# A cross-attention kernel: the shared-bank pieces reordered, the Gram copy moved to GpSimd, and VectorE's four products of a unit made one product and one sum

## The edit

- The bank order has the query projection Q01 ahead of the second output half OUT1. ScalarE empties K_TRANSPOSED ahead of the exponentials of its slot and TILES01 behind them, and splits `x` later in slot 0.
- VectorE's evacuations of the bank and the image-prompt softmax come directly behind the row maximum, ahead of `y_times_p`.
- `y_times_p` is one multiplication of 2 x 232 = 464 columns into `yp` and then one sum over 116 columns for each of four rows, in place of four instructions that multiply and sum 116 columns each.
- The normalized image-prompt tokens are prepared once as a table (`ipnhi`, `ipnlo`), so that VG gives final values. `g_blocks` is then two plain copies, on GpSimd; before it was a copy and two multiplications on VectorE.
- The last product of the image-prompt softmax is two three-operand instructions of 80 columns; the product of mask and reciprocal (`fscale`) goes.
- GpSimd spreads the image-prompt keys in every batch, in place of copying them from a table, and begins `k_blocks` only after the image-prompt softmax of the pass.

```diff
--- before.py
+++ after.py
@@ -60,7 +60,7 @@
 NORMS = len(NORM_POSITIONS)
 Q01, Q2, K_ROWS, K_TRANSPOSED, VG, PIP, TILE2, TILES01, OUT0, OUT1 = range(10)
-PIECES = [(K_ROWS, 1), (K_TRANSPOSED, 1), (OUT1, -3), (Q01, 2), (PIP, -2), (TILE2, -2), (TILES01, -2),
+PIECES = [(K_ROWS, 1), (K_TRANSPOSED, 1), (Q01, 2), (OUT1, -3), (PIP, -2), (TILE2, -2), (TILES01, -2),
           (VG, 1), (OUT0, -2), (Q2, 2)]
 PASSES = range(-2, B + 3)
 BANK_ORDER = [(piece, b + off) for b in PASSES for piece, off in PIECES if 0 <= b + off < B]
...
@@ -613,9 +612,9 @@
                     last.then_inc(bank_free, 1)
                 elif piece == VG:
                     wait(act, y_mm, UNITS * (b - 1))
-                    wait(act, g_spread, b)
                     copy(rhs[par][:, 0, ZW:YW], sharedP[0:T, 0:T])
-                    copy(ip_products[:], sharedP[0:T, T:T_ALL])
+                    both = rhs[par][:].rearrange("p j x -> p (j x)")[:, 0:2 * YW].rearrange("p (r x) -> p r x", r=2)
+                    copy(both[:, :, 0:N_IP], sharedP[0:T, T:T_ALL].unsqueeze(1).broadcast_to([T, 2, N_IP]))
                     for r in range(2):
                         at = r * YW + ZW - DH
                         last = copy(rhs[par][:, :, at:at + DH],
...
@@ -646,7 +645,7 @@
                 act.wait_ge(c_in[b % 2], 16 * (b // 2 + 1))
                 if b:
                     act.wait_ge(*mm_of(VG, b - 1))
-                copy(chi, cT[b % 2][:]).then_inc(split_hi, 1)
+                copy(chi[:, :, 0:T], cT[b % 2][:, :, 0:T]).then_inc(split_hi, 1)
             def exp_unit(b, u):
...
@@ -687,20 +686,20 @@
                 nc.scalar.activation(fexp[:], fsh[:], ACT.Exp).then_inc(fexp_done, 1)
             split_wq()
-            BEFORE_EXP = (PIP, TILE2, TILES01)
+            BEFORE_EXP = (K_TRANSPOSED, PIP, TILE2)
             for b in PASSES:
                 for s in range(UNITS):
                     piece, off = PIECES[s]
                     if piece in BEFORE_EXP:
                         bank_piece(piece, b + off)
-                    if s == 0:
-                        split_x(b + 2)
                     exp_unit(*unit(b, s + 1))
                     if s % HALF == HALF - 1:
                         max_rows(b, s // HALF)
                     if piece not in BEFORE_EXP:
                         bank_piece(piece, b + off)
+                    if s == 0:
+                        split_x(b + 2)
                     exp_transposed(*unit(b, s - 6))
                     if s == 1:
                         ip_exp(b - 2)
...
@@ -832,14 +829,14 @@
                 wait(dve, yp_done, UNITS * b + u)
                 if u in (0, FIRST[2]):
                     wait(dve, norm2c_done, NORMS * (b - 2) + 1 + FIRST.index(u) // 2)
-                for q in range(QB):
-                    for h in range(2):
-                        at = ZW + h * T
-                        i = q * H + 2 * PAIR_AT[u] + h
-                        last = v.scalar_tensor_tensor(yp[:, 2 * q + h, :], yP[u % 2][:, q, at:at + T], 1.0,
-                                                      prob[:, u, 2 * q + h, :], ALU.mult, ALU.mult,
-                                                      accum_out=norm2[b % 2][:, i:i + 1])
-                last.then_inc(yp_done, 1)
+                g_columns = slice(ZW, ZW + 2 * T)
+                v.tensor_tensor(yp[:].rearrange("p (q h) t -> p q (h t)", q=QB), yP[u % 2][:, :, g_columns],
+                                prob[:, u].rearrange("p (q h) t -> p q (h t)", q=QB), ALU.mult
+                                ).then_inc(yp_written, 1)
+                dve.wait_ge(yp_written, UNITS * b + u + 1)
+                pair = PAIR_AT[u]
+                v.tensor_reduce(norm2[b % 2][:].rearrange("p (q h) -> p q h", q=QB)[:, :, 2 * pair:2 * pair + 2],
+                                yp[:].rearrange("p (q h) t -> p q h t", q=QB), AX, ALU.add).then_inc(yp_done, 1)
             def evac_zlo(b, u):
                 if not is_unit(b, u):
...
@@ -849,23 +846,14 @@
                 z = yP[u % 2][:, :, 0:2 * (YW + T)].rearrange("p q (h x) -> p q h x", h=2)[:, :, :, 0:ZW]
                 v.tensor_copy(heads_of(zlo[b % 2], u), z).then_inc(zlo_done, 1)
-            def g_blocks(b):
-
-
-                if not is_batch(b):
-                    return
-                par = b % 2
-                dve.wait_ge(*free_of(VG, b))
-                v.tensor_copy(rhs[par][:, 1:, ZW:YW], rhs[par][:, 0:1, ZW:YW].broadcast_to(
-                    [T, PAIRS - 1, T]))
-                for r in range(2):
-                    at = r * YW
-                    last = v.tensor_tensor(
-                        rhs[par][:, :, at:at + N_IP],
-                        ip_products[:].unsqueeze(1).broadcast_to([T, PAIRS, N_IP]),
-                        ipinv[0:T, b * N_IP:(b + 1) * N_IP].unsqueeze(1).broadcast_to([T, PAIRS, N_IP]),
-                        ALU.mult)
-                last.then_inc(g_spread, 1)
+            def ip_table():
+
+                dve.wait_ge(ip_inv, 1)
+                v.tensor_tensor(ipT, ipT, ipinv.broadcast_to([P, KE, B * N_IP]), ALU.mult).then_inc(ip_tables, 1)
+                dve.wait_ge(ip_tables, 1)
+                v.tensor_copy(ipnhi[:], ipT).then_inc(ip_tables, 1)
+                dve.wait_ge(ip_tables, 2)
+                v.tensor_tensor(ipnlo[:], ipT, ipnhi[:].bitcast(f32), ALU.subtract).then_inc(ip_tables, 1)
             def split_x(b):
...
@@ -917,14 +905,15 @@
                 dve.wait_ge(fsum_done, b + 1)
                 v.reciprocal(frec[:], fsum[:]).then_inc(frec_done, 1)
                 dve.wait_ge(frec_done, b + 1)
-                v.tensor_tensor(fscale[:].rearrange("p (q h) -> p q h", q=QB),
-                                frec[:].rearrange("p (q h) -> p q h", q=QB),
-                                smask[:].unsqueeze(2).broadcast_to([P, QB, H]), ALU.mult).then_inc(fscale_done, 1)
-                dve.wait_ge(fscale_done, b + 1)
                 if b >= 2:
                     dve.wait_ge(*mm_of(PIP, b - 2))
-                v.tensor_tensor(pip[b % 2][:].rearrange("p q (h n) -> p (q h) n", n=N_IP), fexp[:],
-                                per_head(fscale), ALU.mult).then_inc(pip_done, 1)
+                for q in range(QB):
+                    heads = slice(q * H, (q + 1) * H)
+                    last = v.scalar_tensor_tensor(pip[b % 2][:, q].rearrange("p (h n) -> p h n", n=N_IP),
+                                                  fexp[:, heads], smask[:, q:q + 1],
+                                                  frec[:, heads].unsqueeze(2).broadcast_to([P, H, N_IP]),
+                                                  ALU.mult, ALU.mult)
+                last.then_inc(pip_done, 1)
             def low_pip(b):
...
@@ -967,11 +956,23 @@
             for b in PASSES:
                 for s in range(UNITS):
                     row_max(*unit(b, s + 1))
+                    if s == 2:
+                        ip_probs(b - 2)
                     if s in (3, 8):
                         max_high(b, s // HALF)
+                    if s == 4:
+                        low_pip(b - 2)
                     y_times_p(*unit(b, s - 8))
                     if s in (3, 8):
                         max_low(b, s // HALF)
+                    if s == 3:
+                        output(b - 3, 1)
+                    if s == 5:
+                        low_output(b - 2, TILE2)
+                    if s == 6:
+                        low_output(b - 2, TILES01)
+                    if s == 8:
+                        output(b - 2, 0)
                     evac_zlo(*unit(b, s - 8))
                     if s == 0:
                         ip_scores(b - 2)
...
@@ -981,25 +982,11 @@
                         split_wv_wo()
                         ip_norms()
                         set_max_columns()
-                    if s == 2:
-                        ip_probs(b - 2)
-                        output(b - 3, 1)
+                        ip_table()
                     if s == 3:
                         norms(b - 1, 0)
-                    if s == 4:
-                        low_pip(b - 2)
-                    if s == 5:
-                        low_output(b - 2, TILE2)
-                    if s == 6:
-                        low_output(b - 2, TILES01)
                     if s == 7:
                         norms(b - 1, 1)
-                    if s == 8:
-                        output(b - 2, 0)
-                    if s == 9:
-                        if b == -1:
-                            dve.wait_ge(ip_inv, 1)
-                        g_blocks(b + 1)
         @block.gpsimd
...
@@ -1035,13 +1022,31 @@
                 if not is_batch(b):
                     return
                 pool.wait_ge(split_hi, 2 * b + 2)
-                g.tensor_tensor(clo[:], cT[b % 2][:], chi.bitcast(f32), ALU.subtract).then_inc(context_low, 1)
+                text = slice(0, T)
```

(78 more changed lines are left out.)

## What the kernel has to compute

```python
q = heads(hidden_states @ W_q)
k_t = heads(text_ehs @ W_k)
v_t = heads(text_ehs @ W_v)
scores_t = einsum('bhsd,bhtd->bhst', q, k_t) * attn_scale
probs_t = softmax(scores_t, axis=-1)
text_out = einsum('bhst,bhtd->bhsd', probs_t, v_t)
k_ip = heads(ip_ehs @ W_k_ip)
v_ip = heads(ip_ehs @ W_v_ip)
attn_scores = einsum('bhsd,bhnd->bhsn', q, k_ip) * attn_scale
qsem = l2norm(einsum('bhst,bte->bhse', probs_t, text_ehs))
ip_n = l2norm(ip_ehs)
fused = attn_scores + 0.5 * einsum('bhse,bne->bhsn', qsem, ip_n)
probs_ip = softmax(fused, axis=-1) * spatial_mask[None, None, :, None]
ip_out = einsum('bhsn,bhnd->bhsd', probs_ip, v_ip)
out = (text_out + ip_out) @ W_out + b_out + residual
```

## Baseline

| | |
|---|---|
| time, median of 3 runs | 1049.06 us (1046.47 to 1049.39) |
| the profiled execution's own time | 1048.83 us |
| its span | 1047.0 us |
| TensorE busy (matmul) | 908.6 us, 87% |
| VectorE busy | 869.2 us, 83% |
| ScalarE busy | 752.8 us, 72% |
| GpSimd busy | 612.8 us, 59% |
| VectorE products `yp` (L839), 1280 of 116 columns | 277.5 us busy, mean 272 ns |
| reading their sums (L839), 1280 | 105.1 us busy, mean 82 ns |
| image-prompt softmax, last product `pip` (L926), 160 columns, in the stretch 496 to 560 us | mean 1395 ns |
| ScalarE idle before `sip` (L660), for the row maximum | 111.8 us |
| TensorE idle before the bank pieces of L401 that begin with `xhi`, for `y_both` (L957) | 36.7 us |

### One profiled run, no edit

The page is one execution under the profiler, slowest core; times in us unless marked ns, Lnnn a source line. Parts: engine busy times, 40 slices in busy tenths (PEclk is TensorE's granted clock), DMA queues, the critical chain, the costliest instruction groups (busy, mean ns, idle before and its releaser), DMA issues. The chain is left out here.

```text
span 1047.0 us, 24861 instructions
## 1 busy us (share of the span) xinstructions
PE 908.6 (87%) x6698; PEld 856.2 (82%) x6698; DVE 869.2 (83%) x4166; ACT 752.8 (72%) x2633; POOL 612.8 (59%) x553
## 2 busy tenths in 40 slices
PE   5588888889988888998888899888889988888995
PEld 4478888888888888888888888888888888888883
DVE  4668888888888888888888888888888888888883
ACT  3377777777777777777777777777778777777760
POOL 3436756656565665656566566666656666665351
PEclk9789999999999999999999999999999999999996
DMA  6434444434344443434444334454434444433310
GB/s 221 113 101 121 110 132 117 117 105 111 98 122 133 118 115 105 111 98 122 131 120 115 103 100 110 122 130 117 115 101 113 104 121 130 119 91 77 82 57 25
DMA packets 71258, 116.50 MB, mean 111 GB/s; under 512 B 15360, under 2 KB 45520, under 8 KB 71120
## 3 DMA queue, kind: packets, MB, share of 16 engines
q1 hardware_dynamic: 70592, 114.75, 41.0%
q10 hardware_dynamic: 528, 0.17, 0.1%
HBM read 41.79 MB, written 10.81 MB: 50 GB/s over the span
## 5 line engine op out<-in xcount | busy, mean ns | idle before, releaser
L663 ACT ACTIVATE prob<-scoresP,nm 128x116 f32<-128x116 f32 x1280 | 358.5, 381 | 0.0
L527 PE MATMUL yP<-rhs,probT 116*128 116x138 f32 x2560 | 354.1, 280 | 0.1
L527 PEld LDWEIGHTS yP<-rhs,probT 116*128 116x128 f32 x2560 | 324.4, 190 | 1.7 <-issue 0.5
L839 DVE SCALAR_TENSOR_TENSOR yp<-yP,prob 128x116 f32<-128x116 f32 x1280 | 277.5, 272 | 39.6 <-PE yP L527 39.1
L1104 POOL TENSOR_TENSOR rnorm<-norm2c,expo 128x24 f32<-128x24 f32 x64 | 226.1, 3533 | 93.7 <-DVE norm2c L891 91.8
L679 ACT ACTIVATE probT<-stP 116x512 f32<-116x512 f32 x320 | 196.8, 615 | 63.6 <-PE stP L513 63.6
L806 DVE TENSOR_REDUCE nm<-scoresP 128x4 f32<-128x464 f32 x320 | 203.1, 635 | 41.4 <-PE scoresP L488 37.2
L513 PE MATMUL stP<-qs,ks 100*116 100x256 f32 x640 | 141.3, 302 | 15.1 <-ACT nmT L672 9.5
L488 PE MATMUL scoresP<-ks,qs 96*128 96x240 f32 x640 | 136.1, 294 | 6.4 <-ACT prob L663 4.6
L660 ACT COPY sip<-scoresP 128x16 f32<-128x16 f32 x320 | 58.6, 183 | 111.9 <-DVE nm L806 111.8
L401 PE MATMUL sharedP<-xhi,Wqhi 128*128 128x256 f32 x288 | 87.3, 308 | 46.4 <-DVE y_both L957 36.7
(11 more groups left out here) (132 smaller groups left out, 1930.6 us busy)
## 6 DMA issues: line engine op xcount, KB each, us to landing
xT<-in_xt SPq DMA_DIRECT2D x32, 384.0 KB, 3.3
qs<-qhi SPq DMA_DIRECT2D x128, 96.0 KB, 2.1
ks<-kdhi SPq DMA_DIRECT2D x128, 90.0 KB, 2.1
xn_both<-in_x SPq DMA_DIRECT2D x32, 320.0 KB, 4.2
out_y<-y_both SPq DMA_DIRECT2D x32, 320.0 KB, 2.3
qs<-qhi SPq DMA_DIRECT2D x128, 64.0 KB, 2.4
cT<-in_ctxt SPq DMA_DIRECT2D x32, 240.0 KB, 3.3
ks<-kdhi SPq DMA_DIRECT2D x128, 60.0 KB, 2.0
```

What stands on the lines that cost most here:

```text
L527: last = mm(yP[u % 2][:, q, h * YW:(h + 1) * YW], probT[:, u % 2, h, q * P:(q + 1) * P], rhs[b % 2][:, PAIR_AT[u], h * ZW:h * ZW + YW], st ...
L663: last = nc.scalar.activation(prob[:, u, k, :], sc[:, k, 0:T], ACT.Exp, bias=nm[:, u // HALF, k // 2, k % 2, u % HALF:u % HALF + 1])
L839: last = v.scalar_tensor_tensor(yp[:, 2 * q + h, :], yP[u % 2][:, q, at:at + T], 1.0, prob[:, u, 2 * q + h, :], ALU.mult, ALU.mult, accum_ ...
```

## Timing with the edit

The kernel now needs 1.2% more time.

| | before | changed |
|---|---|---|
| median | 1049.22 us, 4 runs (1046.47 to 1050.12) | 1061.66 us, 4 runs (1059.76 to 1064.90) |
| ratio to before | | 1.0121, 95% interval 1.0089 to 1.0154 |
| span of the profiled execution | 1047.0 us | 1058.2 us |
| TensorE busy (matmul) | 908.6 us, 87% | 915.3 us, 86% |
| VectorE busy | 869.2 us, 83% | 913.9 us, 86% |

The period is read from the starts of the last product of the image-prompt softmax: 138.66 and 963.77 us before, 140.63 and 969.27 us after, both times 27 batches apart. So of the 11.2 us by which the span grew, 2.0 arise before the second batch, 3.5 in the 27 steady ones and 5.7 in the drain behind them.

What follows compares the result with a forecast made beforehand. TensorE was taken as nearest to bounding the steady part, held back mostly by the one shared bank. Saving 1.5 us a batch less about 0.7 us gave 26 us over 32 batches: 1023 us, between 985 and 1062.

Steps and rivals of the forecast that it cites:

- The saving on the bank: TensorE's weight loads on the shared bank: about half of some 3 us of waits a batch goes, 1.5 us.
- VectorE's pair: VectorE's product and sum of 464 columns, 0.64 and 0.63 us, one after the other: about 4 us more a batch.
- VectorE's balance: VectorE's total a batch: longer products against Gram copy and image-prompt products leaving; about level, at most 1 us up.
- the 2 us forecast: GpSimd's busy time: gains about 2 us, with more than 10 us free.
- The cost of VectorE's fuller first slots: VectorE's first four slots become fuller than TensorE's, which takes about 0.7 us a batch off the saving.
- the sum: Whole kernel: 1.5 us saved a batch less about 0.7 us, 0.8 us in 32 batches: 26 us.
- The strongest other way named: Longer VectorE pair delays row maxima and bank releases, VectorE becomes the limit: 0.5 us more a batch, 1065 us; slower overall: 0.24.

## Review

### Why the prediction was wrong

The prediction was 1023 us, faster by 2.5%, in a range of 985 to 1062 us; measured were 1061.66 us, slower by 1.2%. That is at the edge of the range and the other way than forecast.

**The main cause.** TensorE's waits moved and were not shortened, and the new one lowers its clock. In a batch it waited 1.36 us for the residual addition, 1.26 for the copy of the transposed keys and 0.29 for the turned row maxima before, 2.9 us in all; afterwards 1.60 us for the turned maxima, 0.91 for the low part of `x` and 0.31 for the maxima's transfer, 2.8 us (waits from 128 to 960 us over 27 batches). Behind the new wait the granted clock fell from 2.4 to 1.2 GHz for about 3.5 us in 16 of 26 batches, which cost 0.63 us each time; with eight products of TensorE made twice in the idle stretch nearly all falls went and the kernel took 1051.66 us. The other half of the cause is that two late paths stand one behind the other, so that easing the first shows the second. VectorE comes 2.3 us late to one row maximum (read at one batch), and behind it the DMA queue issues the maxima's transfer only 5.7 us after a store that waits for the moved output half. With the first path eased alone (one GpSimd subtraction delayed, so that VectorE's squares of the norms are short) the kernel took 1071.0 us; with the transfer also put ahead of the store it took 1020.38 us, at a period of 29.20 us and a clock of 1.00. So the change with these two edits is 2.8% faster than the kernel before, and 1.2% slower as it stands. The place of the transfer was not tried alone, nor either edit in the kernel before, so how the 2.8% divides is open. By place, the steady period is 30.69 us in place of 30.56, 3.5 us in all where 26 less were forecast; 2.0 us more arise before it and 5.7 behind it.

**The saving on the bank, forecast as 1.5 us a batch: right.** The waits for the addition and the keys went, 2.6 us, and 0.9 us came back as the wait for `x`, since the query projection now comes a slot earlier: 1.7 us. With the second output half put back ahead of the query projection, all else as changed, the kernel took 1076.95 us, 15 us more.

**VectorE's pair, forecast as about 4 us more a batch: right in size.** It is 0.44 us a unit, 4.4 us a batch. The estimates of 0.64 and 0.63 us for its two instructions measured 635 and 636 ns.

**VectorE's balance, "at most 1 us up": too low.** Busy time rose from 26.6 to 28.0 us a batch (723.86 and 758.79 us of 832 us, times the period). Not counted was that GpSimd's work runs beside VectorE's short instructions (GpSimd's own time rose by 0.5 us a batch, not the 2 us forecast). The square of the norms took 589 ns in place of 177, the products with the inverse norms 779 in place of 307, the row-maxima cast 315 in place of 178: 2 x 0.41 + 0.47 + 2 x 0.14 = 1.6 us a batch, of which the squares stand just ahead of the late row maximum. With GpSimd's subtraction moved away they took 177 ns again and TensorE's wait fell by 0.8 us. The prediction asked only whether GpSimd has time to spare, and not what it stands beside. The kernel before paid for this too, elsewhere: its last product of the image-prompt softmax takes 1395 ns beside GpSimd's spread of the keys, and 352 ns in the same kernel with nothing but the pair added, where it starts behind that spread.

The Trainium skill says in "SBUF — State Buffer", section "SBUF: two separate sides", that VectorE and GpSimd share one pair of ports; whichever starts first holds it for its whole instruction, and a VectorE instruction with two SBUF inputs needs it against a GpSimd instruction that reads SBUF. By that rule a short instruction that starts second lasts until GpSimd's ends. The trace agrees: GpSimd's subtraction runs from 512.86 to 514.13 us, the first of the two squares from 513.16 to 514.17, and the second takes 0.17 us again; and the product of 464 columns, with one input in PSUM, takes 635 ns whether GpSimd works or not.

**The cost of VectorE's fuller first slots, forecast as 0.7 us a batch: the step that failed.** It measured 1.3 us more of waiting for the turned maxima, 0.3 for their transfer and 0.4 for the clock (0.63 x 16/26), 2.0 us. Against the 1.7 us saved that makes 0.3 us a batch lost; the period shows 0.13. The prediction took the lateness as an average and did not follow it through ScalarE's program, where the copy of the maxima stands behind exponentials that wait for the late maximum; nor through the DMA queue's, where the maxima's transfer stands behind the store of the piece that was moved. And it priced idle time of TensorE at its length, without the clock.

**The drain was not in the sum.** With the pair put back to four products the last three batches took 66.2 us in place of 71.1; before, they took 65.5 us. The pair costs 5 us there. VectorE is busy for 62.93 us of the 71.1, against 53.88 of the 65.5 before.

**The strongest other way named was near.** A limit by VectorE's longer pair, 0.5 us a batch, at 1065 us: the time is within 3.3 us of it, but in the steady part it is 0.13 us a batch, and by another path; that the numbers are near is luck. VectorE isn't full: with four products instead, and 17% of its time idle, the changed kernel still took 1057.56 us, at no shorter period. The pair as the main cost holds only for the old order, where alone it cost 46 us, and for the drain.

What stays open: why the kernel with the first path eased alone is slower than the changed one, 1071.0 against 1061.7 us; the intervals of their ratios, 1.0144 to 1.0249 and 1.0089 to 1.0154, touch. In its trace the wait for the transfer grew by 1.4 us a batch, to 1.7, and the first path gave back 0.8 us; the least period is the same, 30.03 us. What makes single batches 32 to 34 us long in it was not isolated.

### What to carry to other kernels

When a piece of work is moved by a slot, follow everything that stands behind its release in every program, the DMA queue's too: there the store of the moved piece sat ahead of a small urgent transfer, and putting the transfer ahead of it was worth 50 us, once the wait ahead of it was eased. Where several waits are ready to take each other's place, removing one shows the next, and a single edit can look useless: one took the kernel to 1071.0 us alone, and together with a second, which was not tried alone, it was worth 41 us. Work that is moved to an idle engine has to be placed against the short instructions that it will run beside, not only counted.

### What the runs showed of the hardware

- GpSimd beside VectorE: instructions of 12 to 160 columns with their operands in SBUF became 1.8 to 3.9 times as long in the mean (177 to 589 ns, 307 to 1204 ns), while those of 464 columns that read PSUM kept their 635 ns. A single square of 12 columns took 1.01 us beside GpSimd's subtraction, and 0.17 us behind it. It isn't so beside every GpSimd instruction: the copies of the row maxima kept 178 ns beside the inverse norms (`rnorm`). With GpSimd's work on the keys started earlier the kernel took 49 us more in all.
- The granted clock fell to half behind a wait of 1.6 us that comes once in 31 us, in 16 of 26 batches; it did not before, with waits of 1.26 and 1.36 us. About 0.9 us of repeated matmuls in the wait took nearly all falls away and made the kernel 10 us faster.
- A DMA issue takes the queue 0.4 to 0.9 us, and the nine issues ahead of the maxima's transfer take 5.7 us, though nothing on the way waits.
